# Item gathers of an attention-pooling recommender kernel: five of unit 0's ahead of the statistics, later units' spread over the work of the unit one back

**Profile.** One profiled execution on the slowest core, in us unless ns is written; L12 is line 12 of the kernel. 1 busy time (PEld: TensorE's weight loads), 2 busy tenths in 40 slices (PEclk: granted clock), 3 DMA queues, 4 the chain that ended last, 5 costly groups with the idle time before them and its releaser, 6 DMA issues.

```text
span 187.1 us, 5867 instructions; the slowest of 8 cores (167.5 to 187.1 us)
## 1 busy us (share of the span) xinstructions
PE 133.5 (71%) x2484; PEld 107.9 (58%) x2486; DVE 115.7 (62%) x324; ACT 95.3 (51%) x229; POOL 75.9 (41%) x73
## 2 busy tenths in 40 slices
PE   0002005492298999999999899899999999898720
PEld 0001004371296678579679579668968978787610
DVE  2499998294159396996476996557799645415000
ACT  2597952393033727718627446463671782762210
POOL 0089902368745656364444544554644200000000
PEclk9999999999558999999999999999999999999555
DMA  3810000934610210730540440281161000000000
GB/s 58 246 54 0 0 0 14 188 59 93 139 19 14 25 27 13 189 27 15 146 76 18 140 71 20 59 156 21 20 196 25 14 5 0 5 5 0 4 0 0
DMA packets 6355, 10.10 MB, mean 54 GB/s; under 512 B 3924, under 2 KB 4228, under 8 KB 6324
## 3 DMA queue, kind: packets, MB, share of 16 engines
q1 hardware_dynamic: 4340, 7.71, 13.8%
q0 software_dynamic: 1984, 1.97, 10.5%
HBM read 9.33 MB, written 0.05 MB: 50 GB/s over the span
## 4 chain that ended last, share of the span: by engine, by line
PE 66%; DVE 13%; ACT 6%; issue 6%; DMA 3%; another core or an unknown queue 2%; SPq 1%; DVEq 0%; ACTq 0%
PE hot_ps L1019 18%; PE pre L1065 18%; PE turned L1045 8%; PE pool_bank L1084 6%; PE pre L1074 5%; PE pre L1045 4%; DVE hidden L597 3%; DMA constants_in<-constants 3%; DVE hidden L607 3%; DVE hidden L594 2%; ACT hidden L904 2%; ACT hot_ids L874 2%; PE pool_bank L1090 1%; ACT exps L913 1%
## 5 line engine op out<-in xcount | busy, mean ns | idle before, releaser
L457 POOL DMA_INDIRECT rows<-emb_item,index x59 | 61.7, 1046 | 61.3 <-PE pre L1065 15.6
L904 ACT ACTIVATE hidden<-pre,bias_q 128x200 f32<-128x200 f32 x96 | 32.5, 433 | 19.0 <-PE pre L1065 18.7
L1019 PE MATMUL hot_ps<-cat_parts,one_hot 128*128 128x96 bf16 x720 | 36.5, 210 | 6.8 <-issue 6.4
L1019 PEld LDWEIGHTS hot_ps<-cat_parts,one_hot 128*128 128x128 bf16 x720 | 33.2, 100 | 12.0 <-issue 11.3
L699 DVE TENSOR_SCALAR one_hot<-hot_ids,constants_in 128x512 bf16<-128x512 f16 (+8 forms) x91 | 38.9, 482 | 0.6 <-DMA hot_ids<-hot_cats 0.4
L1065 PE MATMUL pre<-seq_t,mix 96*32 96x200 f32 x768 | 37.5, 335 | 2.3 <-ACT hidden L904 0.8
L722 DVE TENSOR_REDUCE rows<-hot_ps 128x160 f32<-128x480 f32 x40 | 25.8, 651 | 21.1 <-PE hot_ps L1019 12.1
L1065 PEld LDWEIGHTS pre<-seq_t,mix 96*32 96x32 f32 x768 | 24.3, 110 | 13.1 <-ACT hidden L904 3.4
L890 ACT ACTIVATE seq_t<-turned 96x512 f32<-96x512 f32 x30 | 16.4, 595 | 14.5 <-PE turned L1045 10.6
L1045 PE MATMUL turned<-constants_in,rows 128*96 128x128 f32 x128 | 18.6, 293 | 2.1 <-issue 1.6
L1045 PEld LDWEIGHTS turned<-constants_in,rows 128*96 128x96 f32 x128 | 15.3, 138 | 3.0 <-issue 2.1
(11 more groups left out here) (145 smaller groups left out, 142.0 us busy)
## 6 DMA issues: line engine op xcount, KB each, us to landing
hot_ids<-hot_cats SPq DMA_DIRECT2D x7, 800.0 KB, 5.9
rows<-emb_item,index POOLq DMA_INDIRECT x59
weights_in<-weights SPq DMA_DIRECT2D x1, 684.5 KB, 6.7
cat_f<-cat_table SPq DMA_DIRECT2D x1, 496.0 KB, 7.6
probs<-exps SPq DMA_DIRECT2D x28, 3.1 KB
ids_in<-ids SPq DMA_DIRECT2D x1, 200.0 KB, 2.6
constants_in<-constants SPq DMA_DIRECT2D x1, 179.5 KB, 5.2
index<-row_index SPq DMA_DIRECT2D x7, 25.0 KB
```

The lines of the kernel that those rows point to most:

```text
L457: pool.indirect_dma_start(dst, None, table, bass.IndirectOffsetOnAxis(ap=index.bitcast(U32), axis=0)).then_inc(done, 16 * tiles_done)
L904: ins = nc.scalar.activation(hidden[s][:, r, :], pre[k % PRE_RING][:, j, 0:L], ACT.Relu, bias=bias[:, r:r + 1])
L1019: ins = mm(hot_ps[n % 2][:, i * D:(i + 1) * D], one_hot[half][:, block_at:block_at + P], cat_parts[:, BASES.index(base + j * P)].rearrange ...
```

**Timings so far.**

| | before |
|---|---|
| device time, median of 3 runs | 189.42 us (189.19 to 189.62) |
| the profiled execution's own time | 189.24 us |
| its span, slowest core (core 6) | 187.1 us |
| spans of cores 0 to 3 | 176.7, 167.5, 174.7, 171.0 us |
| spans of cores 4 to 7 | 184.3, 185.9, 187.1, 186.9 us |
| TensorE busy | 133.5 us (71%) |
| VectorE, ScalarE, GpSimd busy | 115.7, 95.3, 75.9 us |
| item gathers on GpSimd (L457) | 59, 61.7 us busy, 1046 ns mean |

**Task.**

```python
def _attention_pool(seq, tgt, w1, b1, w2, b2):
    t = jnp.broadcast_to(tgt[:, None, :], seq.shape)
    cat = jnp.concatenate([seq, t, seq - t, seq * t], axis=-1)
    h = jax.nn.relu(cat @ w1 + b1)
    logits = h @ w2 + b2
    w = jax.nn.softmax(logits, axis=1)
    return jnp.sum(w * seq, axis=1)

cand = jnp.concatenate([emb_item_id[cand_item_id], emb_item_cat[cand_item_cat]], axis=-1)
exp_seq = jnp.concatenate([emb_item_id[exp_item_id], emb_item_cat[exp_item_cat]], axis=-1)
ipv_seq = jnp.concatenate([emb_item_id[ipv_item_id], emb_item_cat[ipv_item_cat]], axis=-1)
exp_out = _attention_pool(exp_seq, cand, att_w1, att_b1, att_w2, att_b2)
ipv_out = _attention_pool(ipv_seq, cand, att_w1, att_b1, att_w2, att_b2)
x = jnp.concatenate([num_feat1[:, None], num_feat2[:, None], user, cand, exp_out, ipv_out], axis=1)
# then 323 -> 200 -> 80 -> 1 with batch norms and relu, and a sigmoid with the prior's logit
```

**Patch.** Unit 0 gathers tiles 0 to 4 before it waits for the counts, instead of three tiles, and two (5, 6) instead of four after the count's branches. The same split holds for all units. `pace` ties the gathers of unit u to points in the work of unit u-1: the first to the last chunk made for u-1, the second and third to blocks 2 and 6 of its rows, the fourth to chunk 1 made for u, the fifth and sixth to hidden steps 2 and 5 of u-1, the seventh to chunk 2 made for u. Before, they were tied to points from the rows of unit u-2 to block 3 of the rows of unit u-1. Category gathers get a semaphore of their own, which is counted up without a gather where none is needed. The numbers of gathers and of bytes stay.

```diff
--- before.py
+++ after.py
@@ -111,7 +111,7 @@
     NB = len(BASES)
     FIRST = 7
     COPIES_BEFORE_EXP = 3
-    LATE = range(4)
+    LATE = range(FIRST - 2, FIRST)
     CUTS = [*range(FIRST, min(FIRST + 3, T)), *range(FIRST + 3, T, 5), T]
     HALF = L // 2
     ROUNDS_OF_8 = -(-HALF // 8)
@@ -335,6 +335,7 @@
         log_odds_ready = sem("log_odds_ready")
 
         gathered = [sem(f"gathered{u}") for u in range(UNITS)]
+        misfits_gathered = [sem(f"misfits_gathered{u}") for u in range(UNITS)]
         probs_moved = [sem(f"probs_moved{u}") for u in range(UNITS)]
         first_mix_scaled = sem("first_mix_scaled")
         first_mix_ready = sem("first_mix_ready")
@@ -472,36 +473,37 @@
                 gather(rows[u][:, t, 0:D_ID], emb_item, index[:, u, 0, t:t + 1], gathered[u], signals)
 
             def gather_cat(u, t):
-                gather(rows[u][:, t, D_ID:D], emb_cat, index[:, u, 1, t:t + 1], gathered[u])
+                gather(rows[u][:, t, D_ID:D], emb_cat, index[:, u, 1, t:t + 1], misfits_gathered[u])
+
+            def no_misfits(u):
+
+                for tiles in (T // 2, T - T // 2):
+                    pool.sem_inc(misfits_gathered[u], 16 * tiles)
 
             def pace(u, i):
 
-                during = u - 2
-                if i == 0 and during >= 0:
-                    pool.wait_ge(turned_ready, (during + 1) * TB)
-                elif i == 1 and during >= -1:
+                during = u - 1
+                if during < 0:
+                    return
+                if i == 0:
+                    pool.wait_ge(hot_ready, CHUNKS_UP_TO[during + 1])
+                elif i == 1:
+                    pool.wait_ge(turned_ready, during * TB + 2)
+                elif i == 2:
+                    pool.wait_ge(turned_ready, (during + 1) * TB - 1)
+                elif i == 3:
                     pool.wait_ge(hot_ready, CHUNKS_UP_TO[during + 1] + 2)
-                elif i == 2 and during >= -1:
-                    if during >= 0:
-                        pool.wait_ge(pre_ready, during * NH + NH // 2)
-                    else:
-                        pool.wait_ge(hot_ready, CHUNKS_UP_TO[during + 1] + 3)
-                elif i == 3 and during >= 0:
-                    pool.wait_ge(pre_ready, (during + 1) * NH)
-                elif i == 4 and during >= -1:
-                    if during >= 1:
-                        pool.wait_ge(pooled_ready, during)
-                    else:
-                        pool.wait_ge(hot_ready, CHUNKS_UP_TO[during + 1] + 4)
-                elif i == 5 and during >= -1:
-                    pool.wait_ge(hot_ready, CHUNKS_UP_TO[during + 2])
-                elif i == 6 and during >= -1:
-                    pool.wait_ge(turned_ready, (during + 1) * TB + 3)
+                elif i == 4:
+                    pool.wait_ge(pre_ready, during * NH + 2)
+                elif i == 5:
+                    pool.wait_ge(pre_ready, during * NH + NH - 1)
+                elif i == 6:
+                    pool.wait_ge(hot_ready, CHUNKS_UP_TO[during + 1] + 3)
 
             def gather_late(u, left_out):
 
                 for i, t in enumerate(LATE):
-                    pace(u, FIRST - len(LATE) + i)
+                    pace(u, t)
                     gather_item(u, t, 1 + left_out // len(LATE) + (i < left_out % len(LATE)))
 
             def gather_more(u, c, count):
@@ -514,7 +516,8 @@
                             gather_item(u, t)
                         gather_more(u, c + 1, count)
                     with pool.Else():
-                        gather_late(u, T - lo + len(hot))
+                        gather_late(u, T - lo)
+                        no_misfits(u)
                 else:
                     with pool.If(count > MISFIT - 1):
                         pool.wait_ge(hot_summed, CHUNKS_UP_TO[u + 1])
@@ -522,7 +525,8 @@
                             gather_cat(u, t)
                         gather_late(u, 0)
                     with pool.Else():
-                        gather_late(u, len(hot))
+                        gather_late(u, 0)
+                        no_misfits(u)
 
             pool.wait_ge(cat_part_ready, 1)
             nc.gpsimd.tensor_tensor(cat_rest, cat_f[:], cat_parts[:, :, 0], ALU.subtract).then_inc(cat_rest_ready, 1)
@@ -538,8 +542,8 @@
             for u in range(UNITS):
                 pool.wait_ge(prefilled, u + 1)
                 pool.wait_ge(index_moved[u], 16)
-                for i, t in enumerate(range(len(LATE), FIRST)):
-                    pace(u, i)
+                for t in range(FIRST - len(LATE)):
+                    pace(u, t)
                     gather_item(u, t)
                 if u == 0:
                     pool.wait_ge(cats_moved, 16)
@@ -1029,7 +1033,8 @@
                     pe.wait_ge(shared_read, sum(b in SHARED for b in blocks))
 
             def turn_rows(u):
-                pe.wait_ge(gathered[u], 16 * 2 * T)
+                pe.wait_ge(gathered[u], 16 * T)
+                pe.wait_ge(misfits_gathered[u], 16 * T)
                 waited = set()
                 after(pe, turned_read, u * TB - 1)
                 after(pe, pre_read, u * NH - 1)
```

**After the run.** The kernel now needs 1.1% less time.

The kernel before took 189.46 us and the changed one 188.60 us, medians of 20 executions each: 0.9 us or 0.5% less. Ratios here compare undisturbed executions alone, and for the changed kernel these are the 8 quickest of 20: 0.9889 (0.9858 to 0.9920), 1.1% faster, 189.46 x 0.0111 = 2.1 us. Later, beside the kernel before once more, the medians were 189.75 and 189.02 us, with a ratio of 0.9997 (0.9906 to 1.0088), which decides nothing by itself. The gain is small, 0.4% and 0.5% by the medians and between nothing and 1.1% by the ratios.

A forecast was written before the change was run, and what follows sets the result against it. TensorE was taken to bound the kernel from unit 1's rows on. A gain of 1.5 us at the start and a loss of 0.5 us at unit 1 gave -1.0 us from 189.4, so 188.4 us, range 185.0 to 191.5.

The forecast's parts named there:

- The gain can come only from the start: From unit 1's rows on, spreading gathers frees nothing on the path; only the start, where GpSimd idles 3.87 us, can gain.
- the gathers are off the path there: From unit 1's rows on, gathers land long before they are wanted and TensorE bounds, 16.0 us a unit.
- Two more gathers fill GpSimd's idle time, so the last of unit 0 is issued 2.5 us sooner: At the start, two gathers of about 1.25 us each fill GpSimd's 3.87 us wait for counts; unit 0's last issues 2.5 us sooner.
- 1.5 of the 2.5 us gained: At the start, of the 2.5 us by which unit 0's last gather is issued sooner, 1.5 us counted as gained.
- half a sentence: At the start, unit 1's gathers also leave the busy stretch of 48 to 57 us; no size given.
- Unit 1's rows wait 0.5 us for the seventh gather, later units don't: After chunk 2 the seventh gather needs 3.2 us; unit 1's rows start 2.6 us later, so some 0.5 us lost.
- 1.2 us of room: In unit 1, pooling start to next rows is 4.4 us against 3.2 us needed, so the seventh gather fits.
- the other side: Late gathers share DMA engines with hot_ids loads, land over 1.2 us later; six units wait about 0.5 us each: 192.9 us; slower 0.35.

**Why the direction was right, and which steps behind it were wrong.**

Times "after hot_cat" below count from VectorE's last step of the indices, some 30 us into the kernel, and are means over four cores of one profiled execution. In every profile the four cores of one die had the longer spans (186.1 us on average against 172.5 before the change) and set the time; they are called the longer die. A chunk is a part of a unit's category rows made on TensorE and summed by VectorE.

**The main cause.** What made the kernel faster is that a run of gathers was broken up. On the longer die gathers issued 0.3 us after one another held up TensorE, VectorE and ScalarE until the run was over. Before, ten such gathers (38.67 to 51.80 us on the slowest core) lay over the chunks and the start of unit 0; VectorE waited 3.62 and 5.11 us there with TensorE's results ready, and TensorE came to the rows of unit 0 at half clock. With unit 1's gathers tied to points of unit 0's work the second run is two or three gathers long, and from hot_cat to the rows of unit 1 the longer die takes 34.4 us instead of 37.8: 3.4 us. That unit 1's gathers are the lever at the start is shown by two kernels that ran on one chip and differ up to there in them alone: with five gathers ahead and the old waits 37.5 us, with unit 1's gathers spread as well 35.5 us, 2.0 us less. The 3.4 us compare profiles of different calls. That the close issue is what holds the engines up is shown by a kernel in which unit 1's last and unit 2's gathers formed a run of seven or eight: the stage beside it took 22.2 to 24.2 us on the longer die, and 14.4 to 15.5 us once GpSimd did 0.54 us of other work after each of unit 2's (0.81 us between two gathers instead of 0.27), with the gathers and bytes unchanged. In that same execution unit 3's gathers had no such pauses, ran together in their turn, and the stage beside them took 22.4 to 24.5 us.

**"The gain can come only from the start": right.** From the rows of unit 1 to those of unit 7, the six full units that follow the start, the longer die took 89.9 us before and 90.1 after. The reason given, that the gathers are off the path there, was too simple: gathers placed badly do lengthen these stages. With the seventh issued right behind the sixth they took 93.2 us, and with the old waits behind a delayed unit 1 the kernel took 2.1% more than before.

**"Two more gathers fill GpSimd's idle time, so the last of unit 0 is issued 2.5 us sooner": wrong.** The idle time wasn't free. The run of gathers ahead of the counts holds up the statistics that the counts come from: unit_stats, VectorE's step that makes the counts, began 6.9 us after hot_cat with three gathers ahead and 9.8 us with five, on the longer die, and 3.6 us either way on the other. The first gather after the counts began at 42.72 instead of 38.67 (hot_cat at 30.02 and 29.12, so 3.2 us later counted from there), which eats what two gathers fewer after it save: unit 0's seventh gather was issued 14.5 us after hot_cat and 14.3 before, no sooner. With this part of the change alone the kernel took 1.0017 of the time before (0.9960 to 1.0073).

**"1.5 of the 2.5 us gained": the term of the sum that was wrong in its cause and too small, though the total came out near.** It was put on unit 0's gathers; the 3.4 us at the start hang on unit 1's, which the forecast named in half a sentence and gave no size. The mark that was there to read was VectorE's wait of 5.11 us on "remote", a releaser the profile can't name, for a chunk of TensorE that had ended 9 us before, in the stretch of the gathers. The forecast left open what the gathers had to do with unit 0's rows at half clock. TensorE had been idle for 1.2, 4.3 and 1.6 us just ahead of them, waiting beside the run of gathers. After the change, idle only 0.6 us at a time there, it ran the stage from the rows of unit 0 to those of unit 1 at a granted clock of 1.00 instead of 0.82, was busy 12.5 us in it instead of 15.3, and eight transposes took 1.04 instead of 1.91 us (the slowest core of each profile). How much of the 3.4 us is this clock and how much waiting wasn't separated. The hold-up doesn't need the half clock to begin: with five gathers ahead and the old waits, one core turned its first eight at full clock (1.04 us), was then fed in pieces beside the gathers, and took 18.7 us for the stage.

**"Unit 1's rows wait 0.5 us for the seventh gather, later units don't": too small.** Unit 1's rows waited 1.0 to 1.3 us on the longer die and up to 2.2 us on the other. The release (0.5 us forecast, 0.6 measured) and the issue (0.9 and 1.0) were near; from the gather's end at 61.53 to TensorE's use at 64.23 it took 2.7 us, not the 1.8 us of the small gather at the start. Later units, where 1.2 us of room had been counted, waited 0.4 to 1.3 us in places, 0.4 to 2.5 us in sum on each longer core. The Trainium skill, page "DMA: Bandwidth & Descriptors", section "Anatomy of one DMA — SWDGE (gpsimd) path", gives a fit of 2.0 us and 1 us for each 436 KB, which for the 32 KB of one gather is an estimate of 2.1 us; the trace's 2.7 us decide.

**The price on the way to the other side.** It was real but hidden. The shorter die paid it: its later stages went from 83.8 to 86.8 us and its rows of unit 1 from 30.6 to 33.6 us after hot_cat, without touching the time. How much of the latter is the change isn't clear: with only the seventh gather's wait left out it was 30.0 us there. On the longer die the price was paid too, and made up for. From the rows of unit 1 to those of unit 7 TensorE's waits for gathers and its idle time put down to "issue", for which the profile names no releaser, grew from 0.7 to 3.5 us, a mean of four cores. Its waits for ScalarE fell from 1.8 to 0.1 us and its busy time from 86.9 to 85.9 us. So the spread gathers served those stages as well, by about as much as they cost them. In another execution of the changed kernel, profiled on another chip, those stages took 92.3 us, and the comparison there was 0.9997 (0.9906 to 1.0088).

**The sum.** Forecast -1.0 us from -1.5 and +0.5; on the longer die the stages give -3.4 + 0.2 + 0.2 = -3.0 us (spans -3.2), and the comparison of times -2.1 us (-0.9 by the medians). That the direction held, and that the medians' 188.6 us lie so near the forecast 188.4, is luck: the large term that was missed has the sign of the one that was forecast.

**What to carry to other kernels.**

Gathers issued from GpSimd weren't free for the other engines here even when nobody waited for them: leave some other work or waiting between two of them (0.8 us was enough in the one run that tried it, 0.3 us was not), and look for "remote" and "issue" waits of other engines that end when a run of gathers ends. A GpSimd queue that is paced by points in another engine's work bunches up as soon as one early wait makes it late, because the points behind it have passed; move the waits of all units together. Before filling an engine's idle time, ask what made the idle time: here the counts that GpSimd waited for were themselves delayed by what GpSimd had issued.

**What the runs showed of the hardware.**

The hold-up belongs to the cores of one die at a time. With runs of gathers as dense and longer nothing was held on the other die: in the kernel before one of its cores issued 18 gathers back to back (36.5 to 59.0 us) and came to the rows of unit 1 26.1 us after hot_cat, against 37.8 on the longer die. On the longer die TensorE was fed about one matmul in 0.73 us late in such a run. Waits of VectorE and ScalarE ended 2.0 and 2.3 us after the run's last gather (5.11 and 12.10 us long); in a third run TensorE was fed slowly until 2.2 us after it, and ScalarE, waiting for TensorE, had sat idle for 10.20 us. In these three long runs the other engines were still served 3 to 5 us after the first gather. In the short run ahead of the counts TensorE was fed in pieces 2 us after it. Which die it is went with the chip and the call and not with the kernel: cores 4 to 7 in five kernels of one call, cores 0 to 3 in three of the other.

Why only one die, and through what the gathers act, is open. DMA traffic alone doesn't explain it. In the run of eight gathers the DMA share was 0.16 and 0.20 in two stretches, 66 to 70 and 70 to 74 us, in which one core of the longer die came to a stop (after the length, the busy time of TensorE, its weight loads, VectorE, ScalarE and GpSimd, then granted clock, DMA share and GB/s):

```profile
66.00:70.00 4.00, 1.95 (x16) 1.70 (x16) 0.81 (x3) 0.00 (x0) 3.19 (x4) 1.00 0.16 27
70.00:74.00 4.00, 0.00 (x0) 0.00 (x0) 0.00 (x0) 0.00 (x0) 1.94 (x3) 0.65 0.20 25
```

One candidate is the writing of the profiler's own records. The Trainium skill, page "NOTIFIC — the notification-queue block", section "Interfaces", says that this block puts back-pressure on its producers when an internal FIFO fills, and that this can stall an engine. No run here shows it. Landing times of gathers were recorded on the shorter die alone, which says that the two dies' records differ, not why.
